# The masks of tiles 4 to 15 are made in a walk with a step of 128 elements

## The diff under test

The one mask operation of each of the tiles 4 to 15 reads and writes the same 2048 elements of each partition, in another order. Before, it goes through them one after another. After, both operands are viewed as 128 columns by 16 blocks with the block number innermost, so that neighbouring elements of the walk lie 128 elements (512 bytes) apart. The masks of the first four tiles and everything else stay as they are.

```diff
             def mask(t):
                 dve.wait_ge(a_tile[t % TS], 16 * ((t - FIRST) // TS + 1))
-                v.tensor_scalar(mask_of(t), a[:, t % RING, :], 1.0, None, ALU.is_equal).then_inc(sem.masks_made, 1)
+                strided = "p (k n) -> p n k"
+                v.tensor_scalar(mask_of(t).rearrange(strided, n=P), a[:, t % RING, :].rearrange(strided, n=P),
+                                1.0, None, ALU.is_equal).then_inc(sem.masks_made, 1)
```

## The computation

```python
q = (x[sub] @ Wq.T + bq).reshape(-1, 8, 64)
k = (x[obj] @ Wk.T + bk).reshape(-1, 8, 64)
att = ((q * k).sum(-1) / np.sqrt(64)).T
scores = zeros((8, n, n)).at[:, sub, obj].set(att)
scores = where((1 - adj).astype(bool)[None], -inf, scores)
scores = scores.at[:, di, di].set(1e-07)
factor = softmax(scores, axis=2).sum(axis=0) / 8
out = layernorm(x + factor @ x, axis=-1)
```

## Baseline

| | before |
|---|---|
| median of 3 runs | 178.95 us (177.05 to 179.41) |
| the profiled execution's own time | 179.09 us |
| span in the profile | 177.1 us |
| TensorE (PE) busy | 150.7 us, 85% |
| VectorE (DVE) busy | 114.1 us, 64% |
| ScalarE (ACT) busy | 56.7 us, 32% |
| GpSimd (POOL) busy | 99.8 us, 56% |
| mean granted TensorE clock | 0.921 of full speed |

### Its profile

The page is one execution under the profiler, slowest core; times in us unless marked ns, Lnnn a source line. Parts: engine busy times, 40 slices in busy tenths (PEclk is TensorE's granted clock), DMA queues, the critical chain, the costliest instruction groups (busy, mean ns, idle before and its releaser), DMA issues.

```text
span 177.1 us, 2345 instructions
## 1 busy us (share of the span) xinstructions
PE 150.7 (85%) x808; PEld 112.4 (63%) x808; DVE 114.1 (64%) x267; ACT 56.7 (32%) x104; POOL 99.8 (56%) x95
## 2 busy tenths in 40 slices
PE   6899899999999389899999999999999999553200
PEld 2468688887778268687877878778777684142000
DVE  2485799669995976969978596965567004365700
ACT  3243242038734144322342331323232335305000
POOL 6777877788777877778887777773004002000020
PEclk9999999999999978999999999999999799965555
DMA  5899999999999997838211131111114201300010
GB/s 143 250 327 342 344 351 386 396 402 401 409 397 380 406 355 193 300 109 306 68 63 64 69 108 60 63 60 60 59 63 151 86 0 59 122 2 2 4 59 0
DMA packets 18611, 32.85 MB, mean 185 GB/s; under 512 B 3874, under 2 KB 9634, under 8 KB 17060
## 3 DMA queue, kind: packets, MB, share of 16 engines
q1 hardware_dynamic: 13300, 27.35, 44.2%
q10 hardware_dynamic: 2448, 4.22, 6.4%
q0 software_dynamic: 2848, 1.10, 3.0%
HBM read 23.99 MB, written 8.67 MB: 184 GB/s over the span
## 4 chain that ended last, share of the span: by engine, by line
PE 55%; DVE 22%; DMA 6%; issue 6%; ACT 4%; SPq 1%; POOLq 1%; DVEq 1%; ACTq 0%
PE main L992 24%; PE main L993 23%; DMA xs<-x 6%; DVE xs L578 3%; DVE stats L582 3%; DVE m L545 2%; DVE folds L552 2%; PE e L1071 2%; DVE folds L619 2%; PE e L1014 1%; ACT stage L390 1%; PE e L1085 1%; DVE xl L530 1%; ACT xh L383 1%; ACT xs L403 1%
## 5 line engine op out<-in xcount | busy, mean ns | idle before, releaser
L322 POOL DMA_INDIRECT adjv<-adj,idx x79 | 94.2, 1193 | 24.7 <-issue 23.8
L992 PE MATMUL main<-xh,m 128*128 128x512 f32 x256 | 104.3, 407 | 1.3 <-DVE m L533 1.1
L993 PE MATMUL main<-xl,m 128*128 128x512 f32 x256 | 101.3, 396 | 0.0
L992 PEld LDWEIGHTS main<-xh,m 128*128 128x128 f32 x256 | 48.8, 190 | 13.5 <-issue 4.0
L993 PEld LDWEIGHTS main<-xl,m 128*128 128x128 f32 x256 | 48.9, 191 | 9.4
L578 DVE SCALAR_TENSOR_TENSOR xs<-main,wrow,xs 128x512 f32<-128x512 f32 x12 | 9.0, 751 | 25.2 <-ACT stage L390 25.2
L411 ACT ACTIVATE xs<-xs,sh,rs 128x512 f32<-128x512 f32 x16 | 13.0, 816 | 15.8 <-DVE sh L590 15.8
L390 ACT ACTIVATE stage<-main 128x512 f32<-128x512 f32 x16 | 9.5, 592 | 26.3 <-PE main L993 26.3
L545 DVE TENSOR_SCALAR m<-a 128x2048 fp32r<-128x2048 f32 x12 | 14.7, 1226 | 2.6 <-DMA a<-adj_blocks 2.6
L530 DVE TENSOR_TENSOR xl<-xs,xh 128x512 fp32r<-128x512 f32 (+1 forms) x11 | 10.2, 930 | 7.6 <-ACT xh L383 7.6
L383 ACT ACTIVATE xh<-xs 128x512 fp32r<-128x512 f32 (+1 forms) x11 | 9.1, 827 | 17.5 <-DMA xs<-x 17.5
(11 more groups left out here) (138 smaller groups left out, 105.6 us busy)
## 6 DMA issues: line engine op xcount, KB each, us to landing
a<-adj_blocks SPq DMA_DIRECT2D x12, 1024.0 KB, 12.0
prod_rows<-stage ACTq DMA_DIRECT2D x16, 257.0 KB, 4.2
out<-xs SPq DMA_DIRECT2D x16, 256.0 KB, 4.0
xs<-x SPq DMA_DIRECT2D x5, 512.0 KB, 9.1
a<-adj_blocks SPq DMA_DIRECT2D x5, 512.0 KB, 10.0
xs<-x SPq DMA_DIRECT2D x6, 256.0 KB, 5.4
a<-adj_blocks SPq DMA_DIRECT2D x6, 256.0 KB, 5.7
adjv<-adj,idx POOLq DMA_INDIRECT x79, 5.8
```

The costliest lines, as they stand in the source:

```text
L322: g.indirect_dma_start(adjv[:, c:c + 1], None, flat, bass.IndirectOffsetOnAxis(idx[:, c:c + 1].bitcast(u32), 0)).then_inc(adj_lot[lot], 16)
L992: mm(main[:, t % 4, :], mask, xh[:, k, :], start=(k == 0), stop=False)
L993: last = mm(main[:, t % 4, :], mask, xl[:, k, :], start=False, stop=(k == T - 1))
```

## On the chip

New time over old: 1.0785, so slower.

| | before | after |
|---|---|---|
| median of 10 runs | 178.92 us (177.05 to 180.58) | 195.36 us (191.25 to 196.98) |
| ratio | | 1.0785 (95%: 1.0707 to 1.0864) |
| the profiled execution's own time | 179.09 us | 194.62 us |
| span in the profile | 177.1 us | 192.8 us |
| mean granted TensorE clock | 0.921 | 0.913 |

Most of the runs after, the profiled one among them, had a lower mean granted clock (0.907 to 0.914) than the others (0.924 to 0.925), and the ratio leaves these out, which gives 193 us on 178.92.

A forecast was written before the change was run, and what follows sets the result against it. The prediction took a VectorE-ScalarE loop to bound the kernel up to tile 8, then the matmuls to 145 us. It added 3.7 + 1 + 1, or 5.7 us, to 178.95 and predicted 185 us, range 179.5 to 194.

The forecast's parts named there:

- The GpSimd gathers do not wait for the masks: Claim that the gathers on GpSimd are not delayed by VectorE's masks; no time was added for them.
- A walk that hops at every element loses the doubled rate: In each of twelve masks: 2048 x 1.04 plus some 0.15 gives 2.3 us, 1.1 us more per mask.
- VectorE's loop with ScalarE up to tile 8: Chain of waits to the matmul at 72.06: three masks give 3.2 us, the one at 36.3 perhaps 0.5; 3.7 us.
- 1 us is lost behind it: From 72 to 111 us: seven masks add 7.5 us against about 7 us of VectorE waiting; tile 10's count costs 1 us.
- 1 us by the clock: The longer TensorE stall may draw out the following stretch at a granted clock of 0.74 and 0.66: 1 us.
- The sum of 5.7 us: Total predicted loss, 3.7 + 1 + 1 us, on 178.95 us.
- After the last mask nothing changes: Claim that the part of the kernel behind the twelfth changed mask adds no time.
- The strongest way to the other side: Rate depends on element count, not step: masks keep 1.22 us, kernel stays at 179 us; within 2% given 0.22.
- the rival beyond it, 197 us: If a mask took say 4 us, the slack would be used up and the kernel end near 197 us; no separate chance.

## Looking back

### Why the prediction was wrong

The forecast was slower, 185 us with a range of 179.5 to 194; the median was 195.36 us, and the ratio of 1.0785 means about 193 us.

**The main cause.** Each mask of VectorE held a gather of GpSimd until the mask had ended. (GpSimd gathers `adj` at the listed pairs by 79 instructions in five lots, and VectorE scans each lot.) With an element step of 128 a mask took 2783 ns in place of 1226, 18.7 us more over twelve of them, and the gathers' busy time grew by 19.1 us, from 94.2 to 113.3; 18.5 us of that stand in gathers that overlap a mask. The third and fourth lot came so late that VectorE waited for them (1.74 and 3.98 us) and TensorE waited 6.7 us for what VectorE makes of them, where before it had not waited for them at all. Late gathers alone suffice: with the old masks and 18.8 us more work for GpSimd the kernel took 196.54 us. VectorE's longer list does not: with nearly as much more work on it, by a sum over part of each mask that does not hold GpSimd (gathers 91.0 us busy), the kernel took 183.84 us. In the traces, at a point behind all gathers that came at 131.68 us before, the changed kernel is 16.9 us late; 7.6 us of that remain in it when 33 of the 79 gathers are taken out of both kernels, and the other 9.3 us are the gathers' share.

**"The GpSimd gathers do not wait for the masks": the step that failed.** It was read off the chain of waits and semaphores, where indeed no gather waits for a mask. The hold is not a wait on a semaphore; it shows only as a gather's own duration. The trace before had it already. These are rows of GpSimd in the kernel before; the row behind them is the mask that VectorE ran meanwhile:

```profile
110.03 0.94 POOL L322 DMA_INDIRECT adjv<-adj,idx  x1 [0.30 <-issue]
111.28 1.91 POOL L322 DMA_INDIRECT adjv<-adj,idx  x1 [0.30 <-issue]
113.50 0.94 POOL L322 DMA_INDIRECT adjv<-adj,idx  x1 [0.30 <-issue]
```

```profile
111.16 1.22 DVE L545 TENSOR_SCALAR m<-a 128x2048 fp32r<-128x2048 f32 x1
```

A gather took 0.94 us undisturbed, and the mean over all was 1193 ns: a quarter more, without a cause, was the sign. About half of that excess (9.1 of 19.9 us) stood in gathers that met a mask, most of the rest in gathers beside operations of VectorE on two tensors. The Trainium skill, SBUF — State Buffer, section "Who interferes with whom", says that VectorE in a mode that uses two ports and GpSimd contend for one pair of ports, and that the one that comes second is blocked for the whole of the other's instruction. By that rule a gather that comes to a running mask grows by about what is left of it; the trace agrees (in the changed kernel 2.28 us of a mask were left, and the gather took 2.00 us more than its neighbours), and with each mask made twice in its old walk the gathers took 105.2 us. It was not decided by which of the two had begun first in the trace: a gather that had begun 0.6 us ahead of its mask took 3.52 us and ended 0.1 us behind it.

**A walk that hops at every element loses the doubled rate, and a mask takes 2.3 us.** Mis-sized: 2.78 us, 1.56 us more in place of 1.1. And the picture behind it was wrong: a comparison that had merely lost the doubling should have left the gathers alone, as the one-source sum over 1184 elements did (gathers issued while it ran took 0.94 or 0.95 us; this is argued from that one operation), but it held them to its end. What is paid for is a hop without a neighbour: with the same blocks walked two neighbouring elements at a time a mask took 1370 ns, and the kernel 177.97 us (ratio 0.9991). The Trainium skill, Vector Engine (DVE) Microarchitecture Reference, section 5.2, has the same line between a lone word and two adjacent ones; here the pairs kept most of the rate, not all of it (1370 against 1226 ns).

**VectorE's loop with ScalarE up to tile 8 carries 3.7 us of the masks into TensorE's stall, 1 us is lost behind it and 1 us by the clock.** The place was right for VectorE's own list. TensorE's waits for folds went from 4.2 to 9.2 us, the longest from 3.70 to 5.62, and only 0.44 us of them came behind the wait that had ended at 72.06 us before. The sum of 5.7 us is close to what VectorE's list costs when it is lengthened alone, 183.84 - 178.86 = 5.0 us, but this is in part luck: the forecast reached it with masks that were too short, and in the trace that run was 7.7 us late at the point behind all gathers and got some back later by a higher granted clock. The 1 us for the clock was too much by these windows of the changed kernel (length, busy us of PE, PEld, DVE, ACT, POOL, granted clock, DMA share, GB/s):

```profile
66.00:68.00 2.00, 1.76 (x12) 1.50 (x13) 1.04 (x3) 0.98 (x3) 1.70 (x2) 0.50 0.51 186
68.00:70.00 2.00, 2.00 (x6) 1.21 (x4) 1.97 (x3) 0.29 (x1) 1.70 (x2) 0.50 0.32 113
70.00:72.00 2.00, 2.00 (x27) 1.77 (x27) 1.87 (x6) 0.45 (x1) 1.70 (x2) 0.85 0.00 0
```

TensorE worked at the lower of its two levels for some 4.4 us behind the long stall, against some 3.4 us before; by an estimate from these clocks, the other level being twice as fast, that is 0.5 us. "After the last mask nothing changes" did not hold either: the last mask began at 122.27 us, and the wait of 3.98 us that ended at 134.84 is a consequence of the gathers that it and the others had held.

**The strongest way to the other side, a rate that depends only on the number of elements,** did not come: 2048 elements took 2783 ns in one order and 1226 in the other.

**The range.** Its upper end, 194 us, and the rival beyond it, 197 us, had been left to the size of one mask alone, at 4 us. A mask of 2.78 us was enough for 193. With each mask made twice in its old walk the gathers ended 11 us later, beside a VectorE that was some 7 us later itself, and nothing waited for them; 19 us was too much.

### What to carry to other kernels

Before a change lengthens an operation of VectorE that reads and writes SBUF at the doubled rate, look at the durations of GpSimd's instructions beside it: if those that meet it are longer than their neighbours, expect GpSimd to pay for the added time too (here 19.1 us for 18.7), and how much slack its results have decides the time. A step of 128 elements was cheap for VectorE as long as two neighbours travelled together (0.14 us a mask against 1.56); where a walk has to hop, try one whose innermost run is at least two elements long. A chain made of semaphores cannot show such a hold, and an engine that lies on no step of it may be the next one to set the end.

### What the runs showed of the hardware that was not expected

The same stretch of matmuls took one of two times in the traces. From the slots (the point behind all gathers) to the last row TensorE has 59 matmul records in every trace. Windows from the slots to the last row of VectorE (length, busy us of PE, PEld, DVE, ACT, POOL, granted clock, DMA share, GB/s): the kernel before, then the one with the sum added on VectorE.

```profile
131.68:146.59 14.91, 14.91 (x59) 11.00 (x59) 4.25 (x21) 4.29 (x9) 1.89 (x2) 0.89 0.21 70
```

```profile
139.38:152.69 13.31, 13.31 (x59) 9.66 (x59) 4.26 (x20) 4.18 (x9) 1.89 (x2) 1.00 0.25 79
```

The same work took 14.91 us at a granted clock of 0.89 and 13.31 us at 1.00; the changed kernel took 14.90 us at 0.89. Those 1.6 us are the larger part of why a delay of 7.7 us at the slots was worth only some 5 us at the end. They are not shown to be an effect of the added work, since the kernel before varies in the same way by itself: of 13 executions, four had a mean granted clock of 0.944 to 0.946 and took 176.2 to 177.4 us, and nine one of 0.912 to 0.926 and 178.4 to 180.9 us. Against the median of those four the sum on VectorE costs 7.0 us. What sets which of the two a run gets was not tested.

Also unexpected: the sum over 1184 elements, with one source and a result of one element, did not hold the gathers, although it ran for 1386 ns. Gathers issued while it ran took 0.94 or 0.95 us.
